# Taking the last image's first six tiles ahead of its last tile, and the last tile in two parts

## The chip, the cores and the metric

One core of a Trainium2 chip runs the whole program in one launch. The metric is device time in microseconds (us), the median of the runs shown. The engines are TensorE (PE in the profile; its weight loads are PEld), VectorE (DVE), ScalarE (ACT), GpSimd (POOL) and SyncE (SP). Each works through its own instructions in order, and they wait for one another by semaphores.

## The reference

Four images of 32 x 32 pixels and 64 channels pass through three residual stages.

```python
x = x + conv_attention(group_norm(x))      # deformable, 3 x 3 taps, 4 groups of 16 channels
t = tokens(x)
t = t + self_attention(layer_norm(t))      # 4 heads of 16, 1024 tokens of one image
t = t + mixture(layer_norm(t))             # 8 experts, the best two of each token
```

In the first stage every pixel has 36 sampled neighbours (4 groups of 9 taps). Each lies at a computed position and is a mix of four pixels of the key and value image; the pixel attends to the nine taps of each group (scores, softmax, weighted sum). The result is projected and added to x. The second stage is dense attention over the 1024 tokens of an image. Everything behind the first stage can be computed for some tokens at a time, but a token's dense attention needs the keys and values of all 1024.

## The kernel before

An image is 8 tiles of 128 tokens, one token to a partition; there are 32 tiles. For each image the program builds a table of neighbourhoods in HBM. For each tile GpSimd issues indirect DMAs, one per tap (32 for a tile of images 1 to 3, 36 in image 0; four taps of the later images, one per group, are made on TensorE instead and come in one small DMA, `load_entries`). They land in `nbr`, which holds two tiles. VectorE's `attend` (line 1233) works a tile off: products with the query (L1251), their sums (L1254), mask and softmax in small steps (the exp on ScalarE, L489), and products with the values (L1272). TensorE sums these over the nine taps (`value_sum`, L711) and VectorE reads the sum at the start of the next tile (`finish_sum`, L1228). The very last tile, 31, has no next one: VectorE sums it itself (L1277). At its end `attend` fills the slot of the tile after the next (`fill`, L1221), and that is what GpSimd's next gathers wait for.

The dense attention of image c runs beside the tiles of image c + 1. For the last image, 3, nothing is left beside it, so `turn3` on VectorE attends tiles 29, 30 and 31, then gives `stage2_done`, and `tail` does the rest:

- `project`: TensorE transposes the attended tiles, ScalarE copies them, TensorE projects them (L698), VectorE adds x and takes the layer norm with ScalarE's square and root; each of these for all eight tiles at once. `keep_awake` puts idle matmuls between (L704).
- `stacks`: TensorE transposes the normalised tokens, makes queries, keys (L891) and values; these are split into bf16 parts by ScalarE and VectorE and stacked for each head by a product with a selection matrix (L914).
- Scores of a head: 16 matmuls of 128 queries by 512 keys (L929) into two banks, and VectorE's maximum over each (L1333); a step waits until the maximum two steps before has been read. Then the head's row of maxima is computed (L1336 to L1340), transposed on TensorE (L936) and copied by ScalarE into the queries' stack (`keep_row`, L548).
- A head's two units of 512 queries: eight steps each of a transposed score product (L991), ScalarE's exp (L555) and, a unit later, products with the values (L950), their copy (`keep_products`, L543) and a fold (L959). In the last image (`apart=False`) the 16 scores of the next head are put into the first 13 of these 16 steps (`SCORE_STEPS`), and the next head's row of maxima comes behind the last step of its odd unit; ScalarE copies the row between two heads.
- `mixture`: row sums, projection, second layer norm, routing and experts; the result is stored.

All of the order is written out by hand, one list of calls per engine. PSUM has eight banks: PA and PC of two each, PB, PD, PE and `desk`.

## Time and profile before

| | us |
|---|---|
| median of 3 runs (lowest, highest) | 1623.49 (1621.16, 1627.96) |
| profiled execution, its time | 1622.58 |
| its span, first to last instruction | 1620.8 |
| busy: PE, PEld | 1098.7, 532.4 |
| busy: DVE, ACT, POOL | 868.1, 451.6, 1036.8 |
| mean granted TensorE clock, of full speed 1.0 | 0.791 |

Busy time is an engine's own work; what matters here is where an engine waits, and for whom. The granted clock has two levels, 0.5 (1.2 GHz) and 1.0 (2.4 GHz); a mean between them is a mixture over the stretch. In a row of the timeline the brackets hold the idle time of the engine before the row and what ended it; ends of matmuls are modelled.

### The profile page before, as it was taken

Reading aid. Unit: us, or ns where it says so; the run is one execution under the profiler, and the core shown is the slowest. Engines: PE = TensorE matmul, PEld = TensorE weight load, DVE = VectorE, ACT = ScalarE, POOL = GpSimd, SP = SyncE. Lnnn points to the kernel's source line nnn. Section 1 sums busy time; section 2 is a strip of 40 time slices with the busy share of each in tenths; the row PEclk is TensorE's granted clock in tenths of the full one; section 3 lists DMA queues with packets and bytes.
Section 4 is the critical chain, followed back from the end, with each engine's and each line's share of the span. In section 5 each row is a group of like instructions: output and inputs, shape, how many; then the busy total and the mean of one; then the engine's idle time right before and its main releaser. Section 6 shows DMA issues by size and latency. Waiting matters only on the chain.

```text
span 1620.8 us, 14795 instructions
## 1 busy us (share of the span) xinstructions
PE 1098.7 (68%) x5182; PEld 532.4 (33%) x5198; DVE 868.1 (54%) x1328; ACT 451.6 (28%) x719; POOL 1036.8 (64%) x1080
## 2 busy tenths in 40 slices
PE   3877977777639476666567767877567668307877
PEld 1535434443324342123333213433322214203213
DVE  5325567346553566553657653667565554635525
ACT  2323313223022033223033323221243221004551
POOL 7077777777777777777777777646777777730000
PEclk9977888977869767878577788788777778657797
DMA  4113222312222212211212121211211122200000
GB/s 143 64 49 117 56 59 56 118 53 59 62 53 85 88 50 56 56 55 53 60 54 54 56 56 53 57 41 48 59 52 53 55 54 56 60 28 1 0 1 7
DMA packets 69889, 90.63 MB, mean 56 GB/s; under 512 B 46400, under 2 KB 47424, under 8 KB 69568
## 3 DMA queue, kind: packets, MB, share of 16 engines
q0 software_dynamic: 33792, 69.27, 15.5%
q1 hardware_dynamic: 10880, 17.31, 3.1%
q10 hardware_dynamic: 25152, 3.15, 1.3%
q8 instruction: 44, 0.72, 0.2%
q14 instruction: 21, 0.17, 0.0%
HBM read 76.56 MB, written 13.11 MB: 55 GB/s over the span
## 4 chain that ended last, share of the span: by engine, by line
POOL 47%; PE 19%; issue 18%; DVE 12%; ACT 3%; DMA 2%; POOLq 0%; SPq 0%; ACTq 0%; DVEq 0%
POOL arena L359 47%; PE PB L950 2%; PE PA L830 2%; PE PB L844 1%; PE PC L991 1%; DVE arena L1251 1%; DVE arena L1254 1%; PE desk L711 1%; PE PA L929 1%; DVE arena L1272 1%; PE PD L818 1%; DVE arena L1394 1%; DVE arena L1215 1%; PE PE L818 1%; PE PA L744 1%
## 5 line engine op out<-in xcount | busy, mean ns | idle before, releaser
L359 POOL DMA_INDIRECT arena<-neighbourhoods,arena x1056 | 1006.9, 954 | 394.5 <-issue 366.7
L1333 DVE TENSOR_REDUCE pmax<-PA 128x1 f32<-128x512 f32 x256 | 166.6, 689 | 105.3 <-PE PA L929 105.2
L711 PE MATMUL desk<-arena,const 128*128 128x256 f32 x558 | 161.2, 421 | 84.1 <-DVE arena L1272 77.2
L991 PE MATMUL PC<-arena 99*128 99x512 bf16 x256 | 115.7, 502 | 105.6 <-ACT arena L555 86.7
L555 ACT ACTIVATE arena<-PC 128x512 f32<-128x512 f32 x256 | 142.6, 596 | 118.0 <-PE PC L991 117.0
L1251 DVE TENSOR_TENSOR arena<-arena,desk 128x2304 f32<-128x2304 f32 x32 | 81.7, 2554 | 137.1 <-DMA arena<-neighbourhoods,arena 135.4
L711 PEld LDWEIGHTS desk<-arena,const 128*128 128x128 f32 x558 | 117.2, 215 | 114.0 <-issue 95.0
L929 PE MATMUL PA<-arena 96*128 96x512 bf16 x256 | 100.9, 412 | 35.2 <-DVE pmax L1333 22.2
L1215 DVE TENSOR_TENSOR arena<-PA,arena 128x1024 f32<-128x1024 f32 x48 | 58.8, 1225 | 112.1 <-PE PC L830 102.2
L991 PEld LDWEIGHTS PC<-arena 99*128 99x128 bf16 x256 | 22.6, 101 | 235.3 <-issue 232.8
L950 PE MATMUL PB<-arena 128*32 128x512 f32 x512 | 90.7, 795 | 6.4 <-ACT ov L543 6.2
L830 PE MATMUL PA<-arena 32*128 32x512 f32 x192 | 63.7, 742 | 43.9 <-DVE arena L1215 37.6
L489 ACT ACTIVATE arena<-arena 128x36 f32<-128x36 f32 x32 | 7.4, 233 | 280.9 <-DVE arena L1261 280.7
L1272 DVE TENSOR_TENSOR arena<-arena,desk 128x2304 f32<-128x2304 f32 x32 | 81.7, 2554 | 1.1
L1254 DVE TENSOR_REDUCE arena<-arena 128x144 f32<-128x2304 f32 x32 | 81.7, 2553 | 1.1
L744 PE MATMUL PC<-arena,wparts 128*128 128x512 bf16 x216 | 55.8, 419 | 29.3 <-DVE arena L1107 17.0
L692 PE MATMUL PA<-const,arena 128*64 128x128 f32 (+1 forms) x128 | 19.3, 301 | 66.9 <-DVEq L1470 37.2
L830 PE MATMUL PC<-arena 32*128 32x512 f32 x192 | 63.5, 742 | 0.0
L704 PE MATMUL PE<-sel,ident 128*128 128x512 bf16 x216 | 61.5, 432 | 1.1 <-issue 0.2
L844 PE MATMUL PB<-arena 128*32 128x512 f32 x384 | 60.1, 704 | 1.1 <-DVE arena L1215 1.1
L929 PEld LDWEIGHTS PA<-arena 96*128 96x128 bf16 x256 | 25.2, 100 | 104.2 <-issue 98.0
L1215 DVE TENSOR_TENSOR arena<-PC,arena 128x1024 f32<-128x1024 f32 x48 | 58.3, 1214 | 0.0
(245 smaller groups left out, 1547.8 us busy)
## 6 DMA issues: line engine op xcount, KB each, us to landing
arena<-neighbourhoods,arena POOLq DMA_INDIRECT x1056
neighbourhoods<-arena SPq DMA_DIRECT2D x8, 1280.0 KB
arena<-taps_in SPq DMA_DIRECT2D x1, 2768.0 KB, 11.8
whole_entries<-arena ACTq DMA_DIRECT2D x12, 128.0 KB, 2.5
arena<-whole_entries ACTq DMA_DIRECT2D x24, 64.0 KB, 2.5
const<-consts_in SPq DMA_DIRECT2D x1, 1084.0 KB, 9.4
y_out<-arena SPq DMA_DIRECT2D x4, 256.0 KB, 2.6
arena<-select_in SPq DMA_DIRECT2D x1, 768.0 KB, 13.2
```

Of the source, the lines that this page charges most:

```text
L359: pool.indirect_dma_start(out=nbr[:, h, j, :], out_offset=None, in_=tables[b], in_offset=bass.IndirectOffsetOnAxis(ap=slot[:, h, j:j + 1], ...
L555: act.activation(PT[:, (u * T + m) % RING, :], t_bank[m % 2], ACT.Exp).then_inc(s["probs_ready"], 1)
L711: last = pe.matmul(sdesk, cst("ident"), prod.rearrange("p (g j c) -> p g j c", g=G, j=K2)[:, :, k, :], start=(k == 0), stop=(k == K2 - 1))
L830: last = pe.matmul(bank[:, 512 * (r % 2):512 * (r % 2) + 512], pick[rows, P * q:P * q + P], y_hat[n % 2][rows, 512 * hf:512 * hf + 512], s ...
L929: pe.matmul(s_bank[i % 2], qs[0:KS, q:q + P], ks[0:KS, k:k + 512], start=True, stop=True)\
L950: last = pe.matmul(pv_bank[q:q + 32, :], vslot[:, m, u // 2, :], PT[:, (u * T + m) % RING, :], start=(m < 4), stop=(m >= 4))
L991: pe.matmul(t_bank[m % 2], ks[0:KS + 3, k:k + P], qs[0:KS + 3, q:q + 512], start=True, stop=True)\
L1215: V.tensor_tensor(weights[i % 2][:, 2 * pair:2 * pair + 2, :], bank[:, :].rearrange("p (c n) -> p c n", c=2), across, ALU.mult)\
L1251: ch.link(V.tensor_tensor(prod.rearrange("p (g j c) -> p g j c", g=G, c=HC), keys, qdesk.unsqueeze(2).to_broadcast([P, G, 4 * K2, HC]), AL ...
L1254: ch.link(V.tensor_reduce(kd[:, :, :].rearrange("p j k -> p (j k)"), prod.rearrange("p (j c) -> p j c", c=HC), AX.X, ALU.add))
L1272: V.tensor_tensor(pv, vals, wdesk.rearrange("p j k -> p (j k)").unsqueeze(2) .to_broadcast([P, 4 * GK, HC]), ALU.mult).then_inc(s["weighte ...
L1333: V.tensor_reduce(pmax[:, i:i + 1], s_bank[i % 2], AX.X, ALU.max).then_inc(s["max_ready"], 1)
```

## The change

The last image's tiles 0 to 5 (`LATE[0]`) and 6 to 7 (`LATE[1]`) are projected, normalised and stacked apart, in functions `late_*` that take the part `p` and do for it what `project` and `stacks` did for eight tiles. The 16 score steps of each head become nine early ones, which need tiles 0 to 5 alone (six of a query tile by keys 0 to 511, three of two query tiles by keys 512 to 767), and seven late ones (four for query tiles 6 and 7, three of two query tiles by keys 768 to 1023). VectorE's order becomes: tile 29; part 0's mean, variance and scale; tile 30; part 0's splits and key stacks; the maxima of ten early steps; tile 31. Tile 31 (`attend_last`) is attended in two parts, groups 0 to 2 and group 3; for that the gathers count up two semaphores, one for each part, and every earlier tile waits for both. Then the remaining 26 early steps of all heads stand between the pieces of part 1.

In the units only the seven late steps of the next head are left. They stand in the first six steps of the even unit; the row of maxima is transposed in the second step of the odd unit, and ScalarE copies it in the middle of that unit. The idle matmuls that are left stand in part 0's projection and norm.

```diff
+LATE = ((0, T - 2), (T - 2, T))
+EARLY_STEPS, LATE_STEPS = T - 2 + (T - 2) // 2, 4 + (T - 2) // 2
+FIRST = (G - 1) * K2
...
+        def late_stack_bank(p, h, which):
+            if p == 0:
+                return (PA, PC)[which]
+            return ((PC[:, 0:512], PC[:, 512:1024]), (PD, PE))[h % 2][which]
+
...
-                            ).then_inc(gathered[h], 16)
+                            ).then_inc(gathered[h][j >= FIRST], 16)
...
-                for t in (29, 30, 31):
-                    sampling(t)
+                sampling(29)
+                late_turn(0)
+                late_deviation(0)
+                late_parts(0)
+                sampling(30)
+                late_stacks(0)
+                last_softmax_exp()
 
             def tail():
-                project(3)
-                stacks(3)
-                later_parts(3)
-                later_stacks(3)
+                late_turn(1)
+                late_deviation(1)
+                late_parts(1)
+                late_stacks(1)
+                keep_row(3, 0)
                 for u in range(UNITS):
-                    if u % 2 == 0:
-                        keep_row(3, u // 2)
-                    unit(3, u)
+                    unit(3, u, row=u // 2 + 1 if u % 2 and u < UNITS - 1 else None)
                 finish(3)
 
             act.sem_inc(s["probs_ready"], 2)
...
+            def late_stack(p, h):
+
+                cols, n = late_columns(p)
+                apart = 1 if p == 0 else 2
+                for which in range(2):
+                    if h >= apart:
+                        hold(pe, s[("stack_kept", "kstack_kept")[which]], 3 * (STACKS - 1, 1)[which] + NH * p + h - apart + 1, s["pe_mark"])
...
+            def late_score(n):
+
+                early = n < NH * EARLY_STEPS
+                h, i = divmod(n, EARLY_STEPS) if early else divmod(n - NH * EARLY_STEPS, LATE_STEPS)
+                if n in (0, NH * EARLY_STEPS):
+                    hold(pe, s["stack_kept"], 3 * (STACKS - 1) + (NH if early else NH + 1), s["pe_mark"])
+                    hold(pe, s["kstack_kept"], 3 + (NH if early else NH + 1), s["pe_mark"])
+                if not early and i == 0 and h:
+                    hold(pe, s["row_kept"], 3 * NH + h + 1, s["pe_mark"])
+                if n >= 2:
+                    hold(pe, s["max_ready"], 3 * NH * 2 * T + n - 1, s["pe_mark"])
+                at = h * N
+                last_tiles = LATE[1][0]
+                if early and i < last_tiles:
+                    products = [(i, 0, 512, 0)]
+                elif early:
+                    j = 2 * (i - last_tiles)
+                    products = [(j + k, 512, last_tiles * P, 256 * k) for k in range(2)]
+                elif i < 4:
+                    products = [(last_tiles + i // 2, 512 * (i % 2), 512 * (i % 2) + 512, 0)]
+                else:
+                    products = [(2 * (i - 4) + k, last_tiles * P, N, 256 * k) for k in range(2)]
+                for q, k0, k1, to in products:
+                    last = pe.matmul(s_bank[n % 2][:, to:to + k1 - k0], qs[0:KS, at + q * P:at + q * P + P],
+                                     ks[0:KS, at + k0:at + k1], start=True, stop=True)
+                last.then_inc(s["scores_ready"], 1)
+
+            def late_image():
+
+                A = NH * EARLY_STEPS
+                late_project(0)
+                keep_awake(3, 2)
+                late_output(0)
+                keep_awake(3, 8)
+                late_turn(0)
+                keep_awake(3, 3)
+                late_queries(0)
+                value_sums(30)
+                late_parts(0)
+                for h in range(NH):
+                    late_stack(0, h)
+                late_scores(0, 12)
+                late_project(1)
+                late_scores(12, 14)
+                late_output(1)
+                late_scores(14, 22)
+                late_turn(1)
+                late_scores(22, 25)
+                late_queries(1)
+                late_scores(25, 31)
+                late_parts(1)
+                late_stack(1, 0)
+                late_stack(1, 1)
+                late_scores(31, A + 3)
+                late_stack(1, 2)
+                late_scores(A + 3, A + 4)
+                late_stack(1, 3)
+                late_scores(A + 4, A + LATE_STEPS)
+                maxima_row(3, 0)
+                hold(pe, s["stack_kept"], 3 * (STACKS - 1) + 2 * NH, s["pe_mark"])
+                hold(pe, s["kstack_kept"], 3 + 2 * NH, s["pe_mark"])
+
+            NEXT_SCORES = [(0, 1), (2,), (3,), (4,), (5,), (6,)] + [()] * 10
 
...
                         if not apart and h < NH - 1:
-                            for i in (SCORE_STEPS + [()] * 3)[hf * T + m]:
-                                scores(c, h + 1, i)
+                            for i in NEXT_SCORES[hf * T + m]:
+                                late_score(NH * EARLY_STEPS + (h + 1) * LATE_STEPS + i)
...
-                        if not apart and h < NH - 1 and (hf, m) == (1, T - 1):
+                        if not apart and h < NH - 1 and (hf, m) == (1, 1):
                             maxima_row(c, h + 1)
...
+            def attend_last():
+
+                t, h, S = TILES - 1, (TILES - 1) % 2, (TILES - 1) * (S2 - 1)
+                finish_sum(3, T - 1)
+                ch = Chain(dve, s["steps2"], S)
+                ch.link(V.tensor_copy(qdesk, qtok[:, t:t + 1, :].rearrange("p o (g c) -> p (o g) c", g=G)))
+                dve.wait_ge(entry_loaded[h], (t // 2 - T // 2) * 16 + 16)
+                for part, (g0, g1) in enumerate(((0, G - 1), (G - 1, G))):
...
+                    top, total = small[:, 192 + g0:192 + g1], small[:, 196 + g0:196 + g1]
+                    await_group(3, t, part)
+                    ch.link(V.tensor_tensor(terms.rearrange("p (g j) c -> p g j c", g=ng), keys,
...
+                                            .to_broadcast([P, ng * K2 * 4, HC]), ALU.mult))
+                    ch.link(V.tensor_reduce(otok[:, T - 1, :].rearrange("p (g c) -> p g c", g=G)[:, g0:g1],
+                                            terms.rearrange("p (g j) c -> p g c j", g=ng), AX.X, ALU.add))
+
...
+            def late_keys(p, h):
+
+                cols, n = late_columns(p)
+                dve.wait_ge(s["stack_ready"], 3 * STACKS + 2 * NH * p + 2 * h + 2)
+                V.tensor_scalar(ks[0:KS, h * N + cols.start:h * N + cols.stop], late_stack_bank(p, h, 1)[0:KS, 0:n],
+                                1.0, None, ALU.mult).then_inc(s["kstack_kept"], 1)
+
...
                 heads(2, 3, 1)
-                for t in (5, 6, 7):
-                    attend(3, t)
+                attend(3, 5)
+                finish_sum(3, 6)
                 dve.sem_inc(s["stage2_done"], 1)
+                late_mean(0)
+                late_variance(0)
+                late_scale(0)
+                attend(3, 6, summed=True)
+                late_parts(0, (0, 0))
+                for h in range(NH):
+                    late_keys(0, h)
+                late_maxima(0, 10)
+                attend_last()
+                dve.sem_inc(s["stage2_done"], 1)
 
             def tail():
-                project(3)
-                stacks(3)
-                for h in range(NH):
-                    maxima(3, h)
+                A = NH * EARLY_STEPS
+                late_maxima(10, 14)
+                late_mean(1)
+                late_maxima(14, 17)
+                late_variance(1)
+                late_maxima(17, 20)
+                late_scale(1)
+                late_maxima(20, 27)
+                late_parts(1, (27, 29))
+                late_maxima(29, 32)
+                late_keys(1, 0)
+                late_keys(1, 1)
+                late_maxima(32, A + 4)
+                late_keys(1, 2)
+                late_keys(1, 3)
+                late_maxima(A + 4, A + LATE_STEPS)
+                late_row(0)
+                for h in range(1, NH):
+                    late_maxima(A + h * LATE_STEPS, A + (h + 1) * LATE_STEPS)
+                    late_row(h)
                 routed = route(3)
                 experts(3, *routed)
 
```

## Rows read from the trace of the kernel before

**Rows 1.** Page, part 4, whole span: shares of the chain that ended last.

```profile
POOL 47%; PE 19%; issue 18%; DVE 12%; ACT 3%; DMA 2%; POOLq 0%; SPq 0%; ACTq 0%; DVEq 0%
```

**Rows 2.** Windows by stage: PE, PEld, DVE, ACT, POOL busy; PEclk, DMA, GB/s.

```profile
1399.87:1439.41 39.54, 6.10 (x18) 4.74 (x18) 11.00 (x18) 0.23 (x1) 28.78 (x31) 0.65 0.19 53
1439.41:1454.26 14.85, 0.00 (x1) 0.04 (x2) 14.11 (x15) 0.23 (x1) 0.00 (x0) 0.50 0.00 1
1454.26:1501.45 47.19, 35.85 (x137) 18.61 (x139) 21.38 (x34) 19.60 (x27) 0.00 (x0) 0.75 0.00 1
1501.45:1520.33 18.88, 16.34 (x56) 4.00 (x57) 11.57 (x21) 11.73 (x19) 0.00 (x0) 0.67 0.00 1
1520.33:1540.79 20.46, 16.71 (x77) 4.10 (x78) 11.29 (x21) 11.22 (x19) 0.00 (x0) 0.92 0.00 0
1561.26:1577.15 15.89, 12.44 (x53) 2.25 (x53) 0.00 (x0) 9.77 (x18) 0.00 (x0) 0.89 0.00 1
```

**Rows 3.** Timeline, GpSimd's gathers and VectorE: start, duration, idle before.

```profile
1398.15 0.94 POOL L359 DMA_INDIRECT arena<-neighbourhoods,arena  x1 [0.30 <-issue]
...
1426.87 0.94 POOL L359 DMA_INDIRECT arena<-neighbourhoods,arena  x1 [0.30 <-issue]
...
1436.85 0.95 POOL L359 DMA_INDIRECT arena<-neighbourhoods,arena  x1 [0.30 <-issue]
1439.41 2.55 DVE L1251 TENSOR_TENSOR arena<-arena,desk 128x2304 f32<-128x2304 f32 x1 [21.66 <-DMA arena<-neighbourhoods,arena]
```

**Rows 4.** Timeline, VectorE and TensorE round tiles 30 and 31.

```profile
1399.45 0.42 DVE L1228 TENSOR_REDUCE arena<-desk 128x64 f32<-128x256 f32 x1 [6.58 <-PE desk L711]
...
1410.81 0.18 DVE L1221 TENSOR_SCALAR arena<-arena 128x36 uint32<-128x36 uint32 x1
1410.92 6.10 PE L711 MATMUL desk<-arena,const 128*128 128x256 f32 x18 [11.51 <-DVE arena L1272]
...
1450.05 3.99 DVE L1277 TENSOR_REDUCE arena<-arena 128x64 f32<-128x2304 f32 x1
```

**Rows 5.** Timeline, projection, layer norm and key stack.

```profile
1457.34 3.65 PE L698 MATMUL PB<-const,tT 65*128 65x64 f32 x16 [0.34 <-ACT tT L501]
...
1464.05 1.28 ACT L496 ACT_TABLE_LOAD   x1
...
1465.35 0.21 ACT L496 ACTIVATE small<-small 128x8 f32<-128x8 f32 x1
1465.59 0.20 DVE L1300 RECIPROCAL small<-small 128x8 f32<-128x8 f32 x1 [0.63 <-ACT small L496]
1465.83 0.69 DVE L1301 TENSOR_TENSOR arena<-arena,small 128x512 f32<-128x512 f32 x1
...
1482.15 1.22 DVE L1325 TENSOR_SCALAR arena<-PC 96x1024 bf16<-96x1024 f32 x1 [3.17 <-PE PC L914]
```

**Rows 6.** Groups by line on VectorE, 1484 to 1501: busy, mean ns, idle before.

```profile
L1333 DVE TENSOR_REDUCE pmax<-PA 128x1 f32<-128x512 f32 x16 | 10.4, 686 | 4.5 <-PE PA L929 4.4
```

**Rows 7.** Timeline, units 4 to 7 of the last image.

```profile
1551.29 0.60 ACT L543 ACTIVATE ov<-PB 128x512 f32<-128x512 f32 x1
...
1558.36 0.61 PE L936 MATMUL PA<-ident,nmz 128*99 128x128 bf16 x8
...
1559.32 0.61 ACT L543 ACTIVATE ov<-PB 128x512 f32<-128x512 f32 x1
1559.94 1.02 ACT L548 ACTIVATE arena<-PA 3x1024 bf16<-3x1024 f32 x1
...
1561.80 1.94 PE L950 MATMUL PB<-arena 128*32 128x512 f32 x8
...
1569.48 0.60 ACT L543 ACTIVATE ov<-PB 128x512 f32<-128x512 f32 x1
...
1574.01 1.06 PE L950 MATMUL PB<-arena 128*32 128x512 f32 x8
...
1576.40 0.60 ACT L543 ACTIVATE ov<-PB 128x512 f32<-128x512 f32 x1
```

More of the change, by code:

```diff
@@ L277, in build @@
         s = {n: sem(n) for n in names}
-        gathered = [s["gathered0"], s["gathered1"]]
+        gathered = [(s["first_gathered%d" % h], s["last_gathered%d" % h]) for h in range(2)]
         entries_written = [s["entries_written0"], s["entries_written1"]]
@@ L553, in unit @@
                         sampling(t)
+                    if row is not None and m == 4:
+                        keep_row(c, row)
                     act.wait_ge(s["scoresT_ready"], c * (UNITS * T) + u * T + m + 1)
@@ new lines, in late_output, with late_turn @@
+            def late_output(p):
+                hold(pe, s["oT_ready"], 3 + p + 1, s["pe_mark"])
+                for t in range(*LATE[p]):
+                    last = pe.matmul(PB[:, t * C:t * C + C], tT[:, t * P:t * P + P], cst("w_proj"), start=True, stop=True)
+                last.then_inc(s["proj_ready"], 1)
+            def late_turn(p):
+                hold(pe, s["tn_ready"], 3 + p + 1, s["pe_mark"])
+                r0, r1 = LATE[p]
+                for t in range(r0, r1):
+                    last = pe.transpose(turned_bank[p][0:64, (t - r0) * P:(t - r0) * P + P], xc[:, t], ident)
+                last.then_inc(s["tn_transposed"], 1)
@@ new lines, in late_queries @@
+            def late_queries(p):
+                hold(pe, s["tT_ready"], 3 + p + 1, s["pe_mark"])
+                cols, n = late_columns(p)
+                for bank, w, ready in ((late_q_bank[p], "a_q", "q_done"), (late_k_bank[p], "a_k", "k_done")):
+                    for at in range(0, n, 512):
+                        end = min(at + 512, n)
+                        last = pe.matmul(bank[:, at:end], cst(w), tT[:, cols.start + at:cols.start + end],
+                                         start=True, stop=True)
+                    last.then_inc(s[ready], 1)
+                if p:
+                    hold(pe, s["v_kept"], 3 + p, s["pe_mark"])
+                for t in range(*LATE[p]):
+                    last = pe.matmul(PD[:, t * C:t * C + C], tT[:, t * P:t * P + P], cst("a_v"), start=True, stop=True)
+                last.then_inc(s["v_done"], 1)
@@ new lines, in late_scores @@
+            def late_scores(first, end):
+                for n in range(first, end):
+                    late_score(n)
+            def late_image():
[31 more added lines that the diff above has]
+                hold(pe, s["kstack_kept"], 3 + 2 * NH, s["pe_mark"])
@@ L1234, in attend @@
+            def attend(b, tile, summed=False):
                 t, h, pair = b * T + tile, tile % 2, b * (T // 2) + tile // 2
-                if tile:
+                if tile and not summed:
                     finish_sum(b, tile)
@@ L1245, in attend @@
                 ch.link(V.tensor_copy(qdesk, qtok[:, bass.ds(t, 1), :].rearrange("p o (g c) -> p (o g) c", g=G)))
[L1246 to L1249 removed]
+                for last_group in range(2):
+                    await_group(b, t, last_group)
+                if b:
                     dve.wait_ge(entry_loaded[h], pair * 16 - (T // 2) * 16 + 16)
```

193 lines of the change are left out of this document (169 added, 24 removed).

## The prediction

> **What bounds the kernel now.** I read the chain that ended last, the windows by stage, then the timeline of the last 225 us. The chain is GpSimd's for nearly half of the span [rows 1]: it issues the gathers of the sampled taps one every 1.248 us ((1436.85 - 1398.15) / 31 between the last tile's 32 [rows 3]), and every engine follows that queue until 1439.41. There VectorE has sat idle 21.66 us for the last tile's taps; over 1399.87 to 1439.41 it is busy 11.00 of 39.54 us and TensorE 6.10 [rows 2]. From 1439.41 nothing is gathered and the image's remaining work stands in one line: the last tile's attention (14.85 us to 1454.26), projection, layer norm, stacks and the first head's scores (47.19), four heads of 18.88, 20.46 (twice, one shown) and 15.89 [rows 2], and 43.65 from 1577.15 to the span's end. The change touches only that line and the idle stretch ahead of it. The gathers stay where they are: the slots of the last tile are filled after tile 29, before anything that moves. Each earlier tile gets one more wait on VectorE, ahead of taps that come in the same order; GpSimd's spacing covers that, and I cost it at nothing. Uncovered, 32 waits at a hop of 0.03 us (below) would be 1 us.
>
> **Prices.** VectorE: 2.55 us for 2304 elements and 1.22 for 1024 [rows 3, 5] give 0.155 + 1.04 ns an element: 0.29 us for 128, 0.42 for 256, 0.55 for 384, 0.95 for 768, 1.95 for 1728, 0.75 for 576. ScalarE: 1.02 us for 1024 and 0.60 for 512 [rows 7] give 0.18 + 0.82 ns an element: 0.39 for 256, 0.81 for 768. A hop between instructions or engines is 0.03 (root to reciprocal, 1465.56 to 1465.59 [rows 5]) to 0.30 (ScalarE's row ends at 1560.96, TensorE starts at 1561.26 [rows 2, 7]). A maximum is 10.4 / 16 = 0.65 us [rows 6].
>
> **A. Tiles 0 to 5 before the last tile's turn.** Start: the sum of tile 29 read, at 1399.87 [rows 4].
> - Projection and layer norm of six tiles: transposes 0.8, ScalarE 0.81, 12 of the 16 projecting matmuls (2.7 at half clock, from 3.65 for 16 [rows 5]; half that at full clock, which I take, since TensorE comes out of 9 value sums), VectorE 3 x 0.55 + 0.17, square 0.5, the Sqrt table load (1.28, the reduction beside it), root, reciprocal and product 0.95, hops 0.6: 8.2 us, to 1408.0. Upper bound: eight tiles take 12.26 now (1454.26 to 1466.52 [rows 2, 5]), of which six eighths are 9.2.
> - Tile 30 starts only now: 11.1 us (1399.87 to the end of its slot fill, 1410.99 [rows 4]), to 1419.1. Its exp stands in ScalarE's queue behind three copies of the query and key parts (to about 1414.5) and a new load of the Exp table (1.28), against 1414.9 without them: 1.0 more, 1420.1.
> - Parts, 4 x 0.95 on VectorE, to 1424.7: hidden, as TensorE has tile 30's value sums ahead of the stacks (6.10 [rows 4]), 1420.0 to 1426.3.
> - Stacks: one bank for the queries and one for the keys, so each head is a key product (1536 columns: 0.64 at full, 1.28 at half clock) and its copy (0.95), with 0.15 of hops: 1.75 to 2.4 a head, VectorE's last copy at 1434.1 (at half clock 1437).
> - Ten maxima: 0.6 + 6.5, to 1441.1.
>
> The taps of the first three groups land by about 1429.3 (the 24th gather, issued at 1426.87 [rows 3], and the 2.56 from the issue of the last to VectorE's start) and the last group's at 1439.4. VectorE comes at 1441.1 and finds both: the split hides nothing and costs its fixed part. One piece is 14.63 us (1439.41 to 1454.04): three 2304-wide passes, a last reduction of 3.99 [rows 4] and 2.99 of small steps. Three groups: 3 x 1.95 + 3.1 + 2.85 = 11.8. One group: 3 x 0.75 + 1.3 + 2.5 = 6.05. With the sum and copy ahead (0.65 and hops) 18.6: the last tile is done at S = 1459.8, **5.5 us later** than 1454.26.
>
> The softmax root and the exp now alternate once more. The Sqrt load shown is 1.28 us and the Sqrt begins 0.02 us behind it [rows 5], so a switch costs 1.28. The Trainium skill (ScalarE: Activation LUTs, What ACT_TABLE_LOAD costs) puts a drain of about 1.38 us on top of such a load; by that rule tile 30 would be 1.4 us later still and S 1461.2, but the trace shows no such gap.
>
> **B. From S to the first unit.** Now: projection, layer norm, parts, stacks and 16 maxima of head 0, 47.19 us. After: two tiles' share of these, with 26 early maxima and 7 late ones of head 0 between them, all on VectorE: 33 x 0.65 = 21.4; layer norm on 128 elements, 7 instructions, 1.9; parts 4 x 0.42 = 1.7; keys 4 x 0.42 = 1.7; row 6 x 0.21 = 1.3: 28.0 us busy. On top its waits for TensorE, whose clock is down after the last tile, as it is now (0.50 over 1439.41 to 1454.26 [rows 2]): 0 at best, 33 x 4.5 / 16 = 9.2 if each maximum waits as in head 0 [rows 6]. I take 6: about 1 for the output matmuls, 2 for queries, keys and values put between scores 24 and 25, 1 for the stacks, 2 for late scores. Then the row to the first unit: transposes 0.6, ScalarE's row 1.02 [rows 7], hops 0.35: 2.0. Sum 36.0, **11.2 less**. Bounds 30 to 39.
>
> **C. The heads.** Now a head carries 16 scores of the next one over two units and ends with its maxima row: after the last exp come a copy (0.60), the row (1.02), and TensorE can only then take up scores and products, at a clock that has dropped meanwhile: the first product behind the row takes 1.94 against 1.06 later [rows 7]. After: 7 scores in the first six steps, the row moved to the middle of the odd unit.
> - A unit without scores and at full clock takes 6.92 (1569.48 to 1576.40), one with 6 scores 8.03 (1551.29 to 1559.32) [rows 7]: 0.185 a score.
> - Even unit: 6.92 + 7 x 0.2 = 8.3. Odd unit: 6.92 + maxima row 0.61 + ScalarE's row 1.02, half of it beside a product on TensorE: 8.1. A head: 16.4 instead of 20.46, 4.0 less, twice.
> - First head, half at half clock now (0.67 [rows 2]): the same 4.0, less 2 x 0.88 (1.94 - 1.06), as unit 1's two products may both fall into the half clock: 2.2 less.
> - Last head: no half-clock product at its start, 0.9 less.
>
> Sum 11.1. Upper bound 13, with both parts of the row wholly hidden. Lower bound 5: the row not hidden at all (1.5), and the clock late by a head (4 products and a fold or two of the second head at 0.88 more each). I take **10 less**, since with fewer scores the clock may rise a little later. What follows the heads (43.65) is unchanged.
>
> **Sum.** +5.5 - 11.2 - 10 = -15.7 on the profiled execution's 1622.58: 1606.9. The median of the runs is 1623.49, 0.9 above it, so 1607.8; I say 1608.
>
> **Rivals.**
> 1. The early block fits the wait. If TensorE stays at full clock and the waits in A shrink by 5.5, VectorE reaches the last tile at 1435.6, the first part runs ahead of the last taps and S = 1454.2, as now. For it: VectorE works only about 28 of A's 41 us (3.3 + 10.8 + 3.8 + 3.8 + 6.5). Against: its other 13 are handovers to TensorE and ScalarE that each step of A needs. Time 1607.8 - 5.5 = 1602; the floor, with part two right behind the last taps (1439.4 + 6.1), is 1594.
> 2. Half clock all through A and B: layer norm +1.3, stacks +2.6, ten maxima +0.7, and VectorE's waits in B at 9.2 instead of 6: +7.8, 1616. For it: the matmuls that keep TensorE busy in that stretch are fewer or gone.
> 3. Slower: half clock in the units. Place: TensorE from 1496 on. It decides if the clock, low through the first unit, doesn't rise in unit 1. Price for units 1 to 7: 14 products at 0.88, less the pair counted above, 10.6; 6 folds, which stream as many columns, 5.3; 56 score products in bf16, a quarter of that each, half of them beside ScalarE, 6: +22, 1630. For it: the first head's stretch shows 0.67 now, with more matmuls. Against: the last head, which has no scores, is at 0.89 [rows 2].
>
> The Trainium skill (TensorE: Matmul & The Clock Gate, What's actually happening) says that the half clock is the default and activity lifts it. By that rule fewer scores in the units would speak against the change, and rival 3 is its extreme; no row shows units with so few scores that begin at half clock.
>
> **Numbers.** My sum, with its own range 1602 to 1614: 0.60. Rival 1: 0.13. Rival 2: 0.17. Rival 3: 0.10. Less than 0.5% (8.1 us) either way, 1615.4 to 1631.6, is about what a measurement can't tell from no change. Faster: 0.60 + 0.13 + a third of rival 2, 0.78. Slower: half of rival 3 and a little for what I can't name, 0.06. Same: 0.16. The range 1599 to 1619 leaves out rival 3 and the floor of rival 1.
>
> **What would show it.** Right: the last gather still at about 1437; no VectorE idle ahead of the last tile's first product that ends with a DMA; that product at about 1441 and its last reduction ending near 1460; the first unit's score product near 1496; heads of about 16.5 us between row copies with no gap on ScalarE after a head. Wrong: VectorE waiting for taps at the last tile (rival 1), a granted clock of 0.5 in stacks and early scores (rival 2) or past unit 1 (rival 3), or gathers that end later than 1439.

## The result

The changed kernel takes 1611.95 us (median of 5 runs, 1609.36 to 1616.14); the kernel before takes 1624.90 beside it (5 runs, 1621.16 to 1627.96). The ratio is 0.9924, with a 95% interval of 0.9901 to 0.9948: by this ratio 12.3 us faster, between 8.4 and 16.1. Forecast were 1608.0 and faster; the time lies in the range of 1599 to 1619. Of the three terms in the forecast's sum, A cost 4.1 us more than forecast in the profiled execution and C gained 2.5 more, and an edit costed at nothing may not be free.

The profiled execution took 1616.14, the highest of its five runs, with a span of 1614.3, 6.5 shorter than before. The page's chain that ended last:

```profile
POOL 41%; PE 24%; issue 16%; DVE 15%; ACT 3%; DMA 1%; POOLq 0%; SPq 0%; DVEq 0%; ACTq 0%
```

GpSimd's share is down from 47% [rows 1]: the chain now leaves the gathers before the last of them, and TensorE and VectorE take its place.

The stages, counted from F, the moment at which VectorE has read the sum of tile 29 (1399.87 before, 1408.28 after). The windows by stage of the changed kernel have their columns as in [rows 2]. The rows are the stretch ahead of the last tile, the last tile, the stretch to the first unit, four heads, what is behind them, and a part of the first row's stretch:

```profile
1408.28:1454.73 46.45, 32.98 (x121) 19.11 (x122) 28.54 (x44) 13.64 (x18) 29.94 (x32) 0.73 0.18 47
1454.73:1472.28 17.55, 0.00 (x0) 0.00 (x0) 16.12 (x28) 0.44 (x2) 0.00 (x0) 0.50 0.00 0
1472.28:1507.91 35.63, 24.99 (x84) 11.76 (x84) 26.70 (x56) 8.02 (x18) 0.00 (x0) 0.55 0.00 0
1507.91:1524.31 16.40, 15.49 (x51) 4.33 (x51) 5.73 (x13) 10.02 (x17) 0.00 (x0) 0.50 0.00 0
1524.31:1540.34 16.03, 13.82 (x72) 3.49 (x70) 5.57 (x13) 11.24 (x21) 0.00 (x0) 0.97 0.00 1
1540.34:1556.32 15.98, 13.27 (x70) 3.48 (x71) 5.56 (x13) 11.00 (x21) 0.00 (x0) 1.00 0.01 2
1556.32:1571.13 14.81, 11.13 (x52) 2.18 (x53) 0.00 (x0) 10.51 (x20) 0.00 (x0) 1.00 0.00 1
1571.13:1614.30 43.17, 31.61 (x130) 15.69 (x132) 22.77 (x41) 7.42 (x10) 0.00 (x0) 0.76 0.03 6
1416.40:1427.90 11.50, 10.36 (x29) 6.65 (x29) 7.01 (x9) 4.42 (x6) 8.76 (x10) 0.50 0.23 57
```

Against [rows 2]:

| stage | before | after | measured | forecast |
|---|---|---|---|---|
| A: F to the last tile done (S) | 54.39 | 64.00 | +9.6 | +5.5 |
| B: S to the first unit | 47.19 | 35.63 | -11.6 | -11.2 |
| C: four heads | 75.70 | 63.22 | -12.5 | -10 (worked out: 11.1) |
| behind them | 43.65 | 43.17 | -0.5 | 0 |
| F to the end | 220.9 | 206.0 | -14.9 | -15.7 |

So 14.9 us are gained behind F, and F itself comes 8.4 later in this execution, which leaves 6.5. The first row shows the mechanism: VectorE is busy for 28.54 us ahead of the last tile's first product, where it had 11.00 [rows 2]. In the third row VectorE is busy for 26.70 of 35.63 us, where it was for 21.38 of 47.19. The heads have 5.6 us of VectorE's maxima where they had 11.3.

Timeline of the changed kernel, round tile 30 and the last tile:

```profile
1410.29 1.52 PE L1019 MATMUL PB<-const,tT 65*128 65x64 f32 x12 [0.55 <-ACT tT L616]
...
1417.12 1.46 PE L1027 MATMUL PA<-const,arena 128*64 128x128 f32 x6 [3.58 <-DVE arena L1667]
...
1419.65 2.81 PE L1037 MATMUL PA<-tT,const 65*128 65x512 f32 x4
...
1422.26 2.77 PE L1037 MATMUL PC<-tT,const 65*128 65x512 f32 x4
...
1422.50 0.81 ACT L631 ACTIVATE arena<-PA 128x768 bf16<-128x768 f32 x1 [3.08 <-PE PA L1037]
...
1425.06 0.81 ACT L634 ACTIVATE arena<-PC 128x768 bf16<-128x768 f32 x1 [1.75 <-PE PC L1037]
...
1425.77 0.79 ACT L635 ACTIVATE arena<-PA 64x768 bf16<-64x768 f32 x1
...
1426.58 1.28 ACT L504 ACT_TABLE_LOAD   x1
...
1427.87 0.23 ACT L504 ACTIVATE arena<-arena 128x36 f32<-128x36 f32 x1
1428.13 0.19 DVE L1504 TENSOR_REDUCE small<-arena 128x4 f32<-128x36 f32 x1 [4.48 <-ACT arena L504]
...
1446.72 0.94 POOL L374 DMA_INDIRECT arena<-neighbourhoods,arena  x1 [0.30 <-issue]
...
1454.73 1.96 DVE L1452 TENSOR_TENSOR arena<-arena,desk 128x1728 f32<-128x1728 f32 x1 [0.23 <-DVE desk L1439]
...
1466.47 0.75 DVE L1452 TENSOR_TENSOR arena<-arena,desk 128x576 f32<-128x576 f32 x1
...
1471.17 1.11 DVE L1470 TENSOR_REDUCE arena<-arena 128x16 f32<-128x576 f32 x1
```

Read from the bottom. The last part's product at 1466.47 waits for nothing, and the first part's waited 0.23 us for VectorE's own copy, not for a DMA: the last gather was issued at 1446.72, 8.0 us before. The 21.66 us of waiting for taps [rows 3] are gone, and VectorE is now later than the taps. Further up stands the longest of VectorE's waits in A: it idles 4.48 us for tile 30's exp (L504). ScalarE comes to the exp late: TensorE's queries (2.81) and keys (2.77) run at half clock (0.50 in the last row of the windows), ScalarE's three copies (L631, L634, L635) wait for them, and the exp is queued behind the copies.

### The profile page after: what moved, and what is told of

Its sections match the earlier page's. It is cut to its first block, busy times and chain, and to the rows that moved or that the text cites. A ratio compares the mean times of both kernels' runs of the same rounds, so it can differ in the third digit from the quotient of the medians.

```text
span 1614.3 us, 14950 instructions
## 1 busy us (share of the span) xinstructions
PE 1119.3 (69%) x5214; PEld 557.2 (35%) x5229; DVE 875.5 (54%) x1364; ACT 453.3 (28%) x728; POOL 1039.8 (64%) x1080
## 4 chain that ended last, share of the span: by engine, by line
POOL 41%; PE 24%; issue 16%; DVE 15%; ACT 3%; DMA 1%; POOLq 0%; SPq 0%; DVEq 0%; ACTq 0%
POOL arena L374 41%; PE PA L898 2%; PE desk L779 2%; PE PD L886 2%; PE PC L812 2%; PE PB L1147 2%; PE PA L812 1%; PE PB L912 1%; DVE arena L1491 1%; DVE arena L1494 1%; PE PC L1188 1%; PE PE L886 1%; DVE arena L1512 1%; PE PA L1092 1%; PE PA L841 1%
## 5 line engine op out<-in xcount | busy, mean ns | idle before, releaser
L1568 DVE TENSOR_REDUCE pmax<-PA 128x1 f32<-128x512 f32 x192 | 124.7, 690 | 75.2 <-PE PA L997 75.1
L1491 DVE TENSOR_TENSOR arena<-arena,desk 128x2304 f32<-128x2304 f32 x31 | 79.2, 2554 | 107.4 <-DMA arena<-neighbourhoods,arena 106.8
L1147 PE MATMUL PB<-arena 128*32 128x512 f32 x512 | 89.1, 781 | 6.7 <-ACT ov L564 6.2
L997 PE MATMUL PA<-arena 96*128 96x512 bf16 x192 | 72.1, 392 | 23.7 <-DVE pmax L1568 18.5
L1512 DVE TENSOR_TENSOR arena<-arena,desk 128x2304 f32<-128x2304 f32 x31 | 79.2, 2554 | 1.1
L504 ACT ACTIVATE arena<-arena 128x36 f32<-128x36 f32 x31 | 7.2, 233 | 217.9 <-DVE arena L1501 217.6
L912 PE MATMUL PB<-arena 128*32 128x512 f32 x384 | 57.5, 674 | 2.1 <-DVE arena L1410 2.1
L772 PE MATMUL PE<-sel,ident 128*128 128x512 bf16 x204 | 56.1, 420 | 1.2 <-issue 0.5
L569 ACT ACTIVATE arena<-PA 3x1024 bf16<-3x1024 f32 x16 | 16.3, 1016 | 117.0 <-PE PA L1004 116.9
L812 PE MATMUL PA<-arena,wparts 128*128 128x512 bf16 x216 | 48.9, 383 | 0.0
```

What stands on the lines that cost most here:

```text
L812: pe.matmul(bank, w[:, k, m0:m0 + P], xparts[i // 2][:, 16 * hf + ky:16 * hf + ky + 16, kx:kx + W], start=(k == 0 and i == 0), stop=False)
L1147: last = pe.matmul(pv_bank[q:q + 32, :], vslot[:, m, u // 2, :], PT[:, (u * T + m) % RING, :], start=(m < 4), stop=(m >= 4))
L1491: ch.link(V.tensor_tensor(prod.rearrange("p (g j c) -> p g j c", g=G, c=HC), keys, qdesk.unsqueeze(2).to_broadcast([P, G, 4 * K2, HC]), AL ...
L1512: V.tensor_tensor(pv, vals, wdesk.rearrange("p j k -> p (j k)").unsqueeze(2) .to_broadcast([P, 4 * GK, HC]), ALU.mult).then_inc(s["weighte ...
L1568: V.tensor_reduce(pmax[:, i:i + 1], s_bank[i % 2], AX.X, ALU.max).then_inc(s["max_ready"], 1)
```

## Experiments

Each is an edit of the changed kernel, unless another is named. Ratios are to the kernel before, in runs beside it, with 95% intervals. The changed kernel once more is the yardstick of the second group.

> The changed kernel once more, unaltered, for its ratio and its stages beside the runs of this call. The first trace of it put tile 30's exp 19.6 us behind tile 29's sum, two later kernels with the same code up to there 17.0 and 17.1. My theory: where the clock falls in that stretch differs from execution to execution, so a second trace of the changed kernel shows 17 to 20 there, and the ratio to before stays 0.992 to 0.993. Rival: 17 is the rule and 19.6 the exception by more than this; then the whole stretch up to the first row copy is 95 to 96 us instead of 98.2.

Measured: ratio 0.9915 (0.9893 to 0.9937), 1611.47. F at 1406.04; F to the end 203.56, 2.4 less than in the first profile, all of it ahead of the last tile: the first product is at F + 43.99 instead of 46.45. VectorE idles 2.33 us for the exp here; queries took 2.15, keys 1.45, so the half clock ended in the middle of them. A's miss is therefore 4.1 us in one execution and 1.6 in the other (43.99 + 17.54 = 61.53 from F to S, forecast 59.9). The first profile is the exception: in this run and in the four below with the same code from F to the exp (one piece, row between, idle matmuls in the last tile, one wait) VectorE idles 2.17 to 2.33 us for it, and the last tile's first product is at F + 43.5 to 44.0. That is the rival of this run's expectation.

### The split of the last tile

```diff
-                last_softmax_exp()
+                sampling(31)
...
+                if t == TILES - 1:
+                    V.tensor_reduce(
...
-                attend_last()
+                attend(3, 7)
```

The last tile is attended in one piece, its sum on VectorE as before.

> The changed kernel, with tile 31 attended in one piece as before (one run of steps, one exp, one last reduction); all else stays. My theory: VectorE comes to the last tile after all of its taps have landed, so the split hides nothing and only repeats small steps. From its first product to its last reduction 14.6 us instead of 17.6 (1454.73 to 1472.28 in the changed kernel's trace), S 3 us earlier, total 3 below the changed kernel's, about 1609. Rival: the split hides the last group's taps; then the one piece starts later, on a wait for a DMA, and the total is equal or up to 3 higher.

Measured: ratio 0.9900 (0.9883 to 0.9917), 1611.27; F to the end 201.95. The windows of this kernel ahead of the last tile and over it (columns as above):

```profile
1406.35:1450.35 44.00, 29.59 (x121) 16.89 (x122) 28.07 (x44) 13.64 (x18) 27.31 (x28) 0.83 0.17 45
1450.35:1464.99 14.64, 0.00 (x0) 0.00 (x0) 13.93 (x14) 0.23 (x1) 0.00 (x0) 0.50 0.00 1
```

14.64 us instead of 17.55, with 14 instructions on VectorE instead of 28: in two parts the tile costs 2.9 us more, and it bought nothing. (The row ahead is 2.45 shorter than in the first profile at a higher clock, 0.83, but no shorter than in the repeat.) In whole times the gain of 2.9 us lies inside the intervals; the stage shows it.

### Tile 30's exp behind the keys

```diff
+                if p == 0:
+                    sampling(30)
...
-                sampling(30)
```

The first two lines stand on ScalarE's side of `late_parts`, behind the copy of the turned tokens (L629) and ahead of the copies of queries and keys; the line that goes was behind all of them.

> The changed kernel, with one instruction moved in ScalarE's order: tile 30's exp stands ahead of the three copies of part 0's queries and keys instead of behind them. My theory of why A was too short in the sum: in the changed kernel VectorE sits 4.48 us in tile 30 until its exp, which waits behind the copies, and these wait for query and key products at half clock. With the exp ahead that wait is about 0.3 us, and everything behind it up to the first unit comes 3 to 4 us earlier: total about 1608.5. Rival: the copies are then late instead (exp and table load, 1.5 us ahead of them), the key and query parts and the stacks start no earlier, and the total falls by less than 1 us.

Measured: ratio 0.9916 (0.9902 to 0.9930), 1613.87; F to the end 201.7. Its timeline:

```profile
1419.61 1.28 ACT L504 ACT_TABLE_LOAD   x1
...
1423.87 0.23 ACT L504 ACTIVATE arena<-arena 128x36 f32<-128x36 f32 x1 [2.98 <-DVE arena L1502]
1424.14 0.19 DVE L1505 TENSOR_REDUCE small<-arena 128x4 f32<-128x36 f32 x1 [0.30 <-ACT arena L504]
```

The table load is now done 2.98 us before VectorE has the scores, and VectorE idles 0.30. The first product of the last tile is at F + 41.42, where 46.45 and 43.99 stood, and F to the end is 1.9 us shorter than in the repeat. So the wait came from the exp's place in ScalarE's queue. The whole time doesn't show the gain: the ratio is that of the changed kernel's repeat (0.9915), as the rival of the expectation has it. In this execution F is at 1408.70, the latest of all, but that doesn't explain a median of five, and why the gain is not in it stays open.

The other way to shorten it is to keep TensorE's clock up, by more idle matmuls in part 0's norm:

```diff
-                keep_awake(3, 8)
+                keep_awake(3, 22)
```

> The changed kernel with 22 idle matmuls instead of 8 behind the projection of tiles 0 to 5, so that TensorE is busy until about the end of that layer norm. My theory: in the changed kernel TensorE falls to half clock there, the transposes and the query and key products take 1.46 + 2.81 + 2.77 us, and tile 30's exp stands behind them; at full clock they take 0.8 + 1.5 + 1.4, the exp comes 15.5 to 16 us behind tile 29's sum instead of 17 to 19.6, and the total falls by 1.5 to 3. Rival: the clock was not the cause (or the idle matmuls run into the transposes and delay them as much): the exp stays at 17 or later, the total within 1.

Measured: ratio 0.9897 (0.9876 to 0.9919), 1609.90; F to the end 202.6. Its timeline:

```profile
1410.33 4.91 PE L772 MATMUL PE<-sel,ident 128*128 128x512 bf16 x22
...
1415.51 0.81 PE L1027 MATMUL PA<-const,arena 128*64 128x128 f32 x6 [0.27 <-DVE arena L1667]
...
1417.31 1.53 PE L1037 MATMUL PA<-tT,const 65*128 65x512 f32 x4 [0.34 <-ACT tT L629]
1418.68 1.45 PE L1037 MATMUL PC<-tT,const 65*128 65x512 f32 x4
...
1423.24 0.19 DVE L1504 TENSOR_REDUCE small<-arena 128x4 f32<-128x36 f32 x1 [1.20 <-ACT arena L504]
```

In the first profile TensorE stood idle for 3.58 us ahead of the six transposes; with 22 idle matmuls it stands for 0.27. Transposes, queries and keys take 0.81, 1.53 and 1.45 instead of 1.46, 2.81 and 2.77, and VectorE idles 1.20 us for the exp, near the 1.3 that the forecast had priced (1.0 and a hop). The first product of the last tile is at F + 42.93. So the half clock behind the norm is what made the wait longer than priced. In whole times the 0.0018 between this run and the repeat lies inside the intervals.

### The row of maxima

```diff
-                keep_row(3, 0)
...
-                    unit(3, u, row=u // 2 + 1 if u % 2 and u < UNITS - 1 else None)
+                    if u % 2 == 0:
+                        keep_row(3, u // 2)
+                    unit(3, u)
...
-                        if not apart and h < NH - 1 and (hf, m) == (1, 1):
+                        if not apart and h < NH - 1 and (hf, m) == (1, T - 1):
```

The row is back between two heads; the scores stay at seven a head.

> The changed kernel, with the heads' row of maxima back where it was: TensorE transposes it behind the last step of the odd unit and ScalarE copies it between two heads. The seven late scores stay. My theory: two parts make the heads shorter, nine fewer scores (9 x 0.185 = 1.7 us a head) and the row off the switch (a gap of about 3 us on ScalarE and a product at half clock, less what the row costs inside: 2.3 a head). So heads 1 and 2 take 18.4 instead of 16.2, the first about 18, the last 15.8: total 7 to 8 above the changed kernel's, about 1619. Rival: the units are bound by ScalarE's exps and copies wherever the row stands, and the scores alone made them longer: total within 1.5 of the changed kernel's.

Measured: ratio 0.9986 (0.9977 to 0.9996), 1624.76. From the first row's copy to the end it takes 115.58 us, the changed kernel 107.86 (1506.44 to 1614.30), the kernel before 120.66. So in the profiles the row's place is worth 7.7 us and the scores taken out of the units 5.1. In whole times this kernel is 0.0062 of the ratio above the changed one, 10 us, and the intervals don't meet. Its first three heads, from row copy to row copy:

```profile
1501.32:1519.70 18.38, 15.65 (x50) 4.36 (x50) 5.73 (x13) 11.85 (x19) 0.00 (x0) 0.50 0.00 0
1519.70:1538.78 19.08, 14.63 (x70) 3.62 (x70) 5.56 (x13) 10.90 (x19) 0.00 (x0) 0.91 0.00 1
1538.78:1557.38 18.60, 14.56 (x70) 3.68 (x70) 5.60 (x13) 10.90 (x20) 0.00 (x0) 0.91 0.00 0
```

Against 16.40, 16.03 and 15.98 us that is 2.0, 3.1 and 2.6 more. The first head has the same granted clock in both kernels (0.50), so its 2.0 owe nothing to the clock; in the other two the clock is lower as well (0.91, against 0.97 and 1.00). The timeline of this kernel round the second head's row:

```profile
1518.10 1.09 ACT L578 ACTIVATE arena<-PC 128x512 f32<-128x512 f32 x2 [1.81 <-PE PC L1189]
...
1519.07 0.60 ACT L564 ACTIVATE ov<-PB 128x512 f32<-128x512 f32 x1
1519.70 1.02 ACT L569 ACTIVATE arena<-PA 3x1024 bf16<-3x1024 f32 x1
...
1522.01 0.60 ACT L578 ACTIVATE arena<-PC 128x512 f32<-128x512 f32 x1 [1.29 <-PE PC L1189]
...
1522.94 1.74 PE L1148 MATMUL PB<-arena 128*32 128x512 f32 x8
```

and that of the changed kernel round its third, in the middle of the odd unit:

```profile
1536.99 0.60 ACT L578 ACTIVATE arena<-PC 128x512 f32<-128x512 f32 x1 [0.70 <-PE PC L1188]
1537.62 1.02 ACT L569 ACTIVATE arena<-PA 3x1024 bf16<-3x1024 f32 x1
...
1538.04 1.06 PE L1147 MATMUL PB<-arena 128*32 128x512 f32 x8
1538.66 2.24 ACT L578 ACTIVATE arena<-PC 128x512 f32<-128x512 f32 x4
```

Between heads no exp starts for 2.9 us (1519.07 to 1522.01): copy, row and a wait for TensorE, whose products then take 1.74. In the middle of a unit a row of 1.02 lies beside a full-clock product (1.06), and the next exp follows without a gap.

### TensorE's clock through the last tile

TensorE does nothing for 17.55 us and B and the first head run at 0.55 and 0.50. Do idle matmuls during the last tile give that back?

```diff
+                keep_awake(3, 66)
```

The line stands behind the first twelve early scores.

> The changed kernel with 66 idle matmuls on TensorE while VectorE attends the last tile, where TensorE was idle for 18 us. My theory: the half clock (0.55 and 0.50) in the stretch behind it and in the whole first head is the price of that idle time. At full clock VectorE's idle time from the last tile's end to the first unit falls from 8.9 to 4 to 6 us, and the first head from 16.4 to about 14.5: total 4 to 6 lower. Rival: the clock falls again within that stretch, since TensorE has only 25 us of work in 36; then both stay as they are, within 1 us.

Measured: ratio 0.9905 (0.9885 to 0.9925), 1611.04; S to the first row's copy 33.94 instead of 34.15. Windows of this kernel: the last tile, three parts of B, and the first head:

```profile
1450.74:1468.30 17.56, 15.23 (x64) 6.56 (x64) 16.13 (x28) 0.44 (x2) 0.00 (x0) 0.93 0.00 0
1468.30:1478.00 9.70, 6.82 (x22) 2.43 (x22) 8.98 (x20) 2.28 (x5) 0.00 (x0) 0.60 0.01 2
1478.00:1488.00 10.00, 7.94 (x24) 4.12 (x24) 7.34 (x14) 2.81 (x9) 0.00 (x0) 0.50 0.00 0
1488.00:1503.70 15.70, 9.67 (x40) 5.03 (x39) 10.32 (x23) 2.93 (x6) 0.00 (x0) 0.61 0.00 0
1503.70:1520.10 16.40, 15.48 (x50) 4.37 (x51) 5.73 (x13) 10.03 (x17) 0.00 (x0) 0.50 0.00 1
```

The theory fell. The last tile runs at 0.93, but the next 9.7 us are at 0.60 already and the 10 behind them at 0.50. So a clock raised ahead of B doesn't last through it; what in B brings it down, no run shows. The Trainium skill (TensorE: Matmul & The Clock Gate, What's actually happening) has the half clock as the default and activity as what lifts it; the first row agrees (0.50 without the idle matmuls, 0.93 with them), and the rows behind it show how little of that is kept.

### The second wait of each tile

The kernel *before*, with two semaphores for the gathers and two waits in each tile, and nothing else of the change:

```diff
-                            ).then_inc(gathered[h], 16)
+                            ).then_inc(gathered[h][j >= (G - 1) * K2], 16)
...
-                    dve.wait_ge(gathered[h], pair * (16 * GK) + 16 * GK)
...
+                for last_group in range(2):
...
+                    dve.wait_ge(gathered[h][last_group], 16 * count)
```

> The kernel before, with only the gathers' count split over two semaphores, and two waits per tile on VectorE instead of one. In the two profiled executions the changed kernel's last image starts 8.4 us later (tile 29's sum read at 1408.28 instead of 1399.87), though nothing but these waits differs ahead of it. My theory: that is the spread from execution to execution, and these waits cost nothing: total as before, 1624.9, within 2 us. Rival: the waits delay slots and with them gathers, on every image; then the total is 4 to 8 above, and the last gather ends past 1441.

Measured: ratio 1.0010 (1.0001 to 1.0019), 1.6 us. The other way round, the changed kernel with one semaphore and one wait (the last tile still in two parts):

```diff
-                            ).then_inc(gathered[h][j >= FIRST], 16)
+                            ).then_inc(gathered[h], 16)
...
-                for last_group in range(2):
-                    await_group(b, t, last_group)
...
+                    dve.wait_ge(gathered[h], pair * (16 * GK) + 16 * GK)
```

> The changed kernel with one semaphore and one wait for a tile's gathers, as in the kernel before; tile 31 is still attended in two parts, of which the first now waits for all of the taps. My theory: the two waits cost the changed kernel 2 to 6 us ahead of the last image, and their early release of the first part gives nothing, since VectorE comes late: tile 29's sum is read at 1400 to 1402, the ratio to before is 0.988 to 0.990 (0.9915 with two waits). Rival: the waits cost nothing, the ratio stays at 0.9915 to 0.9925.

Measured: ratio 0.9897 (0.9881 to 0.9912), 1606.89; F at 1403.14. That is 0.0018 (3 us) below the changed kernel's repeat, which ran in another group; the intervals overlap. How far a program differs from itself was measured by the kernel before once more:

> The kernel before, unaltered, for a second trace of it. Seven traces of kernels with two waits per tile read tile 29's sum at 1404 to 1409, two with one wait (the kernel before and the combined one) at 1400. My theory now: the second wait on VectorE does cost something ahead of the last image, so this trace reads it at 1400 to 1402 again. Rival: 1400 was chance, and this trace lies at 1404 or later as well.

Measured: ratio 1.0015 (0.9998 to 1.0031), 1626.21; F at 1399.31. So 1.6 us of whole time are no proof. The traces add this: eight profiles of kernels with two waits have F at 1405.70 to 1408.70 (mean 1406.9); six with one wait at 1399.31 to 1407.23 (mean 1402.0). In some of the late ones much of it stands in one wait of GpSimd for a slot, which begins near 1050 us. The kernel before, the changed kernel, and the kernel before with two waits, each from GpSimd's timeline:

```profile
1068.35 0.94 POOL L359 DMA_INDIRECT arena<-neighbourhoods,arena  x1 [18.73 <-DVE arena L1221]
```

```profile
1077.51 0.94 POOL L374 DMA_INDIRECT arena<-neighbourhoods,arena  x1 [23.88 <-DVE arena L1416]
```

```profile
1075.48 0.95 POOL L359 DMA_INDIRECT arena<-neighbourhoods,arena  x1 [23.71 <-DVE arena L1221]
```

In these two kernels with two waits GpSimd waits 5 us longer here, of the 8.4 and 6.4 by which F is late. But one kernel with a single wait (all edits and the idle matmuls, below) shows 23.76 there as well, and the repeat of the changed kernel 19.41 with F 6.2 late. If the second wait costs anything, whole times make it 1.6 to 4 us (1.6 and 3 here, 3.9 by the reckoning under "Together"); that it does, and by which engine's order, stays open.

### Together

One piece, the exp ahead, and one semaphore with one wait, by the edits shown above:

> The changed kernel with the last tile in one piece, tile 30's exp ahead of the copies, and one semaphore and one wait for a tile's gathers as in the kernel before. My theory: the three add up, as each takes away something else of VectorE's line: 3 us of the last tile, 2 to 4 of the wait for the exp, about 1.5 of waits ahead of the last image. Total 5 to 8 below the changed kernel's, a ratio to before of 0.987 to 0.989. Rival: once VectorE is early enough, the taps of the last group bind it: the last tile's first product then waits for a DMA and the sum falls short by 2 or more.

Measured: ratio 0.9870 (0.9849 to 0.9891), 1604.15, 7.3 us less than the changed kernel beside it, and the intervals don't meet. F at 1400.26, F to the end 200.14. Its windows ahead of the last tile and over it:

```profile
1400.26:1443.16 42.90, 30.94 (x121) 17.47 (x122) 28.13 (x44) 13.41 (x18) 29.35 (x31) 0.80 0.19 50
1443.16:1457.80 14.64, 0.11 (x1) 0.00 (x0) 13.92 (x14) 0.23 (x1) 0.00 (x0) 0.50 0.00 1
```

Behind F it gains 3.4 us on the repeat (203.56 to 200.14), 2.9 of them in the last tile; that leaves 3.9 of the 7.3 for the stretch ahead of F (in the two profiled executions F is 5.8 earlier). It is faster than both kernels. With the 22 idle matmuls added:

> The combined kernel (one piece, exp ahead of the copies, one wait) with 22 idle matmuls in part 0's norm. My theory: with the exp ahead, the half clock in the key and query products hits only the parts behind them; at full clock the stacks begin about 1 us earlier and the last tile with them: 42 instead of 42.9 us from tile 29's sum, ratio 0.986. Rival: VectorE now reaches the last tile as its taps land (2.8 us behind them in the combined kernel), or the value sums of tile 30 hold the stacks anyway: no change, 0.987.

Measured: ratio 0.9870 (0.9855 to 0.9885), 1602.70; F at 1407.23, F to the end 199.57. No difference: with the exp ahead, the idle matmuls shorten what VectorE no longer waits for. And this kernel with six early maxima ahead of the last tile instead of ten:

```diff
-                late_maxima(0, 10)
+                late_maxima(0, 6)
```

TensorE's order is moved with it: eight early scores instead of twelve ahead of part 1's projection.

> The kernel of the run ahead of this with six early maxima ahead of the last tile instead of ten; the other four stand behind it. My theory: VectorE reaches the last tile about 2 us earlier, about when its taps land, and the four maxima (2.6 us) fill idle time that VectorE has behind it (8.7 of 35.5 us in the combined kernel), so the first unit comes 1 to 2 us earlier: ratio 0.985. Rival: the idle time there is TensorE's own chain at half clock, the four maxima add their 2.6 us to it, and the total is the same.

Measured: ratio 0.9905 (0.9889 to 0.9922), 1607.40: 0.0035 slower, though the last tile starts 2.1 us earlier (F + 40.16, against 42.26). Its first product, on VectorE's timeline:

```profile
1442.07 2.56 DVE L1493 TENSOR_TENSOR arena<-arena,desk 128x2304 f32<-128x2304 f32 x1 [0.20 <-DMA arena<-neighbourhoods,arena]
```

It waits for the taps again, 0.20 us, so with six maxima the work just fills the wait for taps; the four that were taken out come back behind S, where S to the first row's copy is 37.3 instead of 34.16. Filling past the last tap is still better here: a maximum placed ahead of the last tile is one less behind S.

## Why the prediction was right, and where not

- **A, the norm of six tiles:** 8.2 us forecast, 8.7 measured (F to 1416.97). The table load rule of the Trainium skill (ScalarE: Activation LUTs, What ACT_TABLE_LOAD costs), a drain of about 1.38 us on top, is not what this trace shows for the switch back either: the load starts 0.02 us behind the copy ahead of it and ends at 1427.86, and the exp starts at 1427.87.
- **A, tile 30:** mis-sized. The wait for the exp was priced at 1.3 us with its hop (1.0 and 0.3); it took 4.48 in the first profile and 2.17 to 2.33 in five others. The step that failed is the clock behind the norm. The forecast argued for full clock at the projection, since TensorE comes out of nine value sums, and there it was right (12 matmuls in 1.52 us, priced at half of 2.7). It let the full clock hold for the queries and keys too, without a reason, although TensorE waits 3.3 to 3.6 us for the norm in between, and behind that wait the clock is at 0.50, in the first profile through the keys, in the others into the queries. The cause is shown by the idle matmuls that fill the wait (1.20) and by the exp put ahead of the copies (0.30).
- **A, stacks and maxima:** 21.65 us forecast from the slot fill to the last tile's first product, with the sum and the copy; 22.4 measured (1432.33 to 1454.73). The stacks ran at full clock, a head every 1.96 us (1.75 to 2.4 forecast).
- **A, the last tile:** 17.85 forecast, 17.55 measured. "The split hides nothing and costs its fixed part" was shown by the tile in one piece: 14.64.
- **B:** 36.0 forecast, 35.63 measured. VectorE's busy time of 28.0 came to 26.70, and the 8.0 beside it (6 of waits and 2.0 for the row) to 8.9; the low clock that was assumed is there (0.55).
- **C:** 10 taken, 12.5 measured. The forecast's own sum of 11.1 was cut for a clock that might rise later. It did rise later: the first head runs at 0.50 throughout, where it had 0.67 [rows 2]. But the first head's own term had paid for that already (2 x 0.88), and it took 16.40 us (forecast 16.7), so the cut of 1.1 was one too many. The next two take 16.03 and 15.98 (forecast 16.4) at 0.97 and 1.00. The part that carried most was the row, 7.7 us, which the forecast had not separated from the scores.
- **The second wait:** costed at nothing, with 1 us if uncovered. Whole times put it at 1.6 to 4 us, none of it beyond doubt, and F comes later in most traces. The forecast's sign of the last gather at about 1437 was not met: it is issued at 1446.72, and gathers that end later than 1439 were named as a sign of being wrong. If it is real, the step that failed is "GpSimd's spacing covers that": it looked at the spacing of gathers, and not at the places where GpSimd itself waits for VectorE to free a slot.
- **The sum:** 15.7 forecast, 14.9 measured behind F, since A's miss (+4.1) and C's (-2.5) partly cancelled, with 0.4 in B and 0.5 behind the heads. In the repeat, where A missed by 1.6, it is 17.3. The whole times give 12.3 and in the repeat 13.8 by its ratio, so by this reckoning 2.6 and 3.5 us were lost ahead of F, where the forecast had nothing. That the time came so close to 1608 is in part luck: misses of both signs make it up.
- **Rival 1** (the early block fits the wait) is false for this kernel: the first product comes 8.0 us behind the issue of the last gather (1446.72 to 1454.73), of which the landing takes 2.56 [rows 3], so about 5.4 us too late, and 8.1 in the repeat. With six maxima, one piece and the exp ahead it just fits, and that doesn't pay. **Rival 2** (half clock through A and B) was partly so: 0.50 over 11.5 us of A, and in B no dearer than priced. **Rival 3** (half clock in the units, slower) is false from the second head on.

## What to carry to other kernels

Work moved into an idle stretch must be followed through every engine's queue: the long new wait came from one small instruction queued behind three copies, and putting it ahead of them took the wait from 2.2 to 4.5 us down to 0.30, though no whole time shows that step by itself. An operation between two loops that stops every engine (here the row) can be worth more than the work moved out of the loops (7.7 against 5.1 us). Where other work already covers a transfer, consuming it in parts gains nothing: splitting the tile cost 2.9 us.

## What the runs showed of the hardware that was not expected

- 66 idle matmuls (64 in the row) over 17.56 us raise the granted clock to 0.93, but the next 9.7 us already have a mean of 0.60 and the 10 behind them 0.50, although TensorE is busy for 6.82 and 7.94 us of them.
- The first head has TensorE busy for 15.49 of 16.40 us (51 matmuls in the row) and stays at 0.50; the second, with 72 of them, is busy for 13.82 of 16.03 at 0.97.
- The clock changes at different moments in two executions of the same program: queries and keys took 2.81 and 2.77 us in one execution of the changed kernel, 2.15 and 1.45 in another.
